# Turning x2 for the convolution: VectorE and transfers for half of it, and the low-rank sums earlier

### Which function is being tuned?

```python
x = x + attn(cond(x, weights, idx), Wq, ..., Wo, bo)      # x: 32 batches, 32 tokens, 512 features
x = x + ffn(cond2(x, log_dt, C, ...), gate, kernel, bias, lora_A, lora_B, ...)

def cond2(u, ...):          # a long convolution over the 512 features, one filter per token position
    y = irfft(rfft(u, n=1024) * rfft(K, n=1024)[None])[..., :512]
    return (y + u * D[:, None]) * mask[:, None, :]

def ffn(x, gate, kernel, bias, lora_A, lora_B, lora_A_shared, lora_B_shared):
    A_eff, B_eff = einsum('bn,nri->bri', gate, lora_A), einsum('bn,nor->bor', gate, lora_B)
    return x @ kernel + bias + (x @ A_eff.T) @ B_eff.T + (x @ A_shared.T) @ B_shared.T
```

### What does the change do?

The groups of x are loaded in another order (0, 2, 4, 6, then 1, 3, 5, 7), so that the half that is complete first holds every second group. After each accumulation of unit 6 VectorE turns that group of x2 in 32x32 blocks into `x2_turn`; sixteen transfers issued by ScalarE bring the blocks to their partitions in `x2p`. TensorE turns the four other groups as before, the last in two parts behind a halved accumulation. `x2p` has another layout: ScalarE's copies write it contiguously, and the convolution reads its weights with a stride of 32 elements. The low-rank sums are turned during unit 6, and their stores and the load of `toep0` are issued ahead of the load of `ffn_raw`.

```diff
+GROUP_AT = (0, 2, 4, 6, 1, 3, 5, 7)
...
-            [("x2p", [P, SEQ, KC, BATCH], F32)])
+            [("x2p", [P, KC, G, BPG, SEQ], F32)])
...
+            [("x2_turn", [P, KC, KC, HG, SEQ], F32)],
...
-                sp.dma_start(x_nat[:, 2 * n:2 * n + 2, :], x_rows[:, 2 * n:2 * n + 2, :]).then_inc(x_in[n], 16)
+                sp.dma_start(x_nat[:, 2 * n:2 * n + 2, :], x_rows[:, GROUP_AT[2 * n]:GROUP_AT[2 * n] + 3:2, :]).then_inc(x_in[n], 16)
...
-            sp.wait_ge(pv_mm, OCT * 8)
-            sp.dma_start(ffn_raw[:], ffn_w.rearrange("(c p) n -> p c n", p=P)).then_inc(ffn_in, 16)
             sp.wait_ge(turned, 2)
             sp.wait_ge(soft, 6 * 7 + 1)
             sp.dma_start(toep0[:], bass.AP(kpad.tensor, 0, [[1, P], [PADL, 16], [1, 512]])).then_inc(toep_in0, 16)
             for c in range(KC):
                 for q in range(4):
                     sp.dma_start(a_scr[quadrant(q), c, :, RANK:], a_turn[quadrant(c), :, q, :]).then_inc(lora_out, 16)
+            sp.wait_ge(pv_mm, OCT * 8)
+            sp.dma_start(ffn_raw[:], ffn_w.rearrange("(c p) n -> p c n", p=P)).then_inc(ffn_in, 16)
             for q in range(4):
                 sp.dma_start(b_scr.rearrange("r g (c q o) -> q r (g c) o", q=4, o=32)[q],
...
             for g in range(G):
-                pool.wait_ge(xt_mm, g + 1)
+                if g < HG:
+                    pool.wait_ge(x2_turned, g + 1)
+                else:
+                    pool.wait_ge(xt_mm, g - 3 if g < 7 else 5)
                 gp.tensor_tensor(acc[:, g, :], acc[:, g, :], fb_rows[:], ALU.add).then_inc(bias_ok, 1)
...
             pe.wait_ge(alo_ok, OCT * 8)
-            for g in range(4):
-                transpose_x2(g)
             project_second(7, 0)
             project_second(7, 1)
+            pe.wait_ge(acc_ok, HG * 7 + 1)
             transpose_x2(4)
             project_second(7, 2)
+            pe.wait_ge(acc_ok, HG * 7 + 2)
             transpose_x2(5)
             project_second(7, 3)
+            pe.wait_ge(acc_ok, HG * 7 + 3)
             transpose_x2(6)
-            transpose_x2(7)
+            pe.wait_ge(acc_ok, HG * 7 + 4)
+            transpose_x2(7, range(0, 2))
+            pe.wait_ge(acc_ok, HG * 7 + 5)
+            pe.wait_ge(x2p_ok, 1)
+            transpose_x2(7, range(2, 4), PV_BANK[0])
...
-                        last = mm(bank(2 + u % 2)[quadrant(q), P * c:FEAT], x2p[:, ch, c, :],
+                        last = mm(bank(2 + u % 2)[quadrant(q), P * c:FEAT], x2p[:, c, :, :, ch].rearrange("p g b -> p (g b)"),
...
-            spin(5, ident[:, :], 7)
-            pe.wait_ge(x2p_ok, G)
+            spin(2, ident[:, :], 7)
+            pe.wait_ge(x2_moved, 16 * BPG * KC)
+            pe.wait_ge(x2p_ok, HG + 1)
             convolve(0)
...
+            act.wait_ge(x2_turned, HG)
+            for b in range(BPG):
+                for k in range(KC):
+                    act.dma_start(x2p[quadrant(k)].rearrange("p c (g e) b s -> p e b (c g) s", e=2)[:, 0, b],
+                                  x2_turn[quadrant(b), k].rearrange("p c g s -> p (c g) s")).then_inc(x2_moved, 16)
...
-            for g in range(G):
-                x2_out(g)
+            for n in range(1, 4):
+                x2_out(n, n + 3)
+            x2_out(4, 7, slice(0, 2))
+            x2_out(5, 7, slice(2, 4), PV_BANK[0])
...
-                if n == 7:
-                    dve.wait_ge(lora, 2 * (2 * NLORA - 1))
-                    v.transpose(a_turn[:]...).then_inc(turned, 1)
-                    v.transpose(b_turn[:]...).then_inc(turned, 1)
-                accumulate(n, (0, 1))
...
+                elif n == 6:
+                    for g in range(HG):
+                        accumulate(n, (g,))
+                        dve.wait_ge(acc_ok, HG * 6 + g + 1)
+                        v.transpose(x2_turn[:, :, :, g, :].rearrange("p k c s -> p c k s"),
+                                    acc[:, g, :].rearrange("p (c k f) -> p c k f", c=KC, k=KC)).then_inc(x2_turned, 1)
+                        if g == 1:
+                            dve.wait_ge(lora, 2 * (2 * NLORA - 1))
+                            v.transpose(a_turn[:]...).then_inc(turned, 1)
+                        if g == 2:
+                            v.transpose(b_turn[:]...).then_inc(turned, 1)
+                else:
+                    accumulate(n, (0, 1, 2))
+
+            for half in range(2):
+                cols = slice(256 * half, 256 * half + 256)
+                if half == 0:
+                    dve.wait_ge(wo_mm, HG * 8)
+                    dve.wait_ge(acc_ok, HG * 6)
+                v.tensor_tensor(acc[:, 7, cols], bank(O_BANK[3])[:, cols], acc[:, 7, cols], ALU.add).then_inc(acc_ok, 1)
```

More of the change, by code:

```diff
@@ L150, in build_program @@
             [("p_blocks", [P, OCT, HG, P], F32)],
-            [("x2p", [P, SEQ, KC, BATCH], F32)])
-        (las_nat, las_t, lbs_nat, lbs_t, kzero), (sm_s, turns, prod), (y_tok, o_stage) = overlay(
+            [("x2p", [P, KC, G, BPG, SEQ], F32)])
+        (las_nat, las_t, lbs_nat, lbs_t, kzero), (sm_s, turns, prod), (x2_turn,), (y_tok, o_stage) = overlay(
             [("las_nat", [P, KC, 32], F32), ("las_t", [P, KC, RANK], F32),
@@ L272, in build_program @@
         mask_ok, x2p_ok, xt_mm = sem("mask_ok"), sem("x2p_ok"), sem("xt_mm")
+        x2_turned, x2_moved = sem("x2_turned"), sem("x2_moved")
         conv_mm, y_ok, ax_mm, axhi_ok, axlo_ok, bhi_ok, blo_ok = (
@@ L413, in _ @@
             for half in (1, 0):
-                sp.dma_start(acc[:, HG * half:HG * half + HG, :], x_rows[:, HG * half:HG * half + HG, :]).then_inc(acc_in[half], 16)
+                sp.dma_start(acc[:, HG * half:HG * half + HG, :], x_rows[:, half:G:2, :]).then_inc(acc_in[half], 16)
             for done in (vq1_out, vq2_out, vk2_out):
@@ L839, in _ @@
                     last = mm(bank(2 + n % 6)[:, P * c:P * c + P], x_nat[:, g, P * c:P * c + P],
-                              mix_w[:, g, :], start=True, stop=True)
+                              mix_w[:, GROUP_AT[g], :], start=True, stop=True)
                 last.then_inc(mix_mm, 1)
@@ L1111, in _, with transpose_x2 @@
                         kern()
[L1113 to L1119, removed]
+            def transpose_x2(g, part=range(KC), to=None):
+                for c in part:
+                    last = nc.tensor.transpose(bank(PV_BANK[g % 4] if to is None else to)[:, P * c:P * c + P], acc[:, g, P * c:P * c + P], ident[:, :])
                 last.then_inc(xt_mm, 1)
@@ L1478, in _, with x2_out @@
                     exp_scores(n + 2)
[L1481 to L1485, removed]
-            for g in range(G):
-                x2_out(g)
+            act.wait_ge(x2_turned, HG)
[3 more added lines that the diff above has]
+                                  x2_turn[quadrant(b), k].rearrange("p c g s -> p (c g) s")).then_inc(x2_moved, 16)
+            def x2_out(n, g, part=slice(0, KC), at=None):
+                act.wait_ge(xt_mm, n)
+                sc.activation(x2p[:, part, GROUP_AT[g], :, :],
+                              bank(PV_BANK[g % 4] if at is None else at).rearrange("p (c b s) -> p c b s", c=KC, b=BPG)[:, part], ACT.Copy).then_inc(x2p_ok, 1)
+            for n in range(1, 4):
+                x2_out(n, n + 3)
+            x2_out(4, 7, slice(0, 2))
+            x2_out(5, 7, slice(2, 4), PV_BANK[0])
             act.wait_ge(ffn_in, 16)
@@ L1874, in _ @@
                     soft_max(n + 2)
-                if n == 7:
-                    dve.wait_ge(lora, 2 * (2 * NLORA - 1))
-                    v.transpose(a_turn[:].rearrange("p g c r -> p (g c) r"), a_sum[:].rearrange("p g (c f) -> p (g c) f", f=32)).then_inc(turned, 1)
-                    v.transpose(b_turn[:].rearrange("p g c o -> p (g c) o"), b_sum[:].rearrange("p g c r -> p (g c) r")).then_inc(turned, 1)
-                accumulate(n, (0, 1))
-                if n % 2 == 1 and n < 7:
-                    split_o(n // 2 + 1, 0)
-                accumulate(n, (2, 3))
+                if n < 6:
+                    accumulate(n, (0, 1))
+                    if n % 2 == 1:
+                        split_o(n // 2 + 1, 0)
+                    accumulate(n, (2, 3))
+                elif n == 6:
[6 more added lines that the diff above has]
+                            dve.wait_ge(lora, 2 * (2 * NLORA - 1))
+                            v.transpose(a_turn[:].rearrange("p g c r -> p (g c) r"),
+                                        a_sum[:].rearrange("p g (c f) -> p (g c) f", f=32)).then_inc(turned, 1)
+                        if g == 2:
+                            v.transpose(b_turn[:].rearrange("p g c o -> p (g c) o"),
+                                        b_sum[:].rearrange("p g c r -> p (g c) r")).then_inc(turned, 1)
+                else:
[6 more added lines that the diff above has]
+                v.tensor_tensor(acc[:, 7, cols], bank(O_BANK[3])[:, cols], acc[:, 7, cols], ALU.add).then_inc(acc_ok, 1)
             dve.wait_ge(fhi_ok, 1)
@@ L1922, in _ @@
```

(2 more changed lines are left out.)

### What did one profiled run look like?

How to read it: one execution, slowest core, us unless ns; L and a number is a source line. 1 busy time by engine, 2 the same in 40 slices (tenths; PEclk the granted TensorE clock), 3 DMA queues, 4 the chain that set the end, 5 groups by cost and what they waited for, 6 DMA issues and landing times.

```text
span 803.7 us, 15196 instructions
## 1 busy us (share of the span) xinstructions
PE 795.6 (99%) x6093; PEld 651.7 (81%) x6093; DVE 643.1 (80%) x646; ACT 332.2 (41%) x374; POOL 520.5 (65%) x451
## 2 busy tenths in 40 slices
PE   9999999999999999999999999999999999999998
PEld 7777888888888888888888888888888888888466
DVE  7799888888888888987889769989899888861442
ACT  4655555555555555572222226322422331322520
POOL 4999887333333333428998995979999999910420
PEclk9999999999999999999999999999999999999999
DMA  7031111111111111304434421456404813418502
GB/s 207 28 85 50 52 52 52 53 52 52 52 52 52 52 52 42 115 2 157 182 139 180 180 105 55 169 79 187 157 1 157 316 61 147 157 50 257 127 18 88
DMA packets 80735, 81.87 MB, mean 102 GB/s; under 512 B 26044, under 2 KB 61212, under 8 KB 78652
## 3 DMA queue, kind: packets, MB, share of 16 engines
q1 hardware_dynamic: 80188, 81.24, 31.2%
q10 hardware_dynamic: 512, 0.13, 0.1%
HBM read 64.97 MB, written 16.40 MB: 101 GB/s over the span
## 4 chain that ended last, share of the span: by engine, by line
PE 91%; DVE 3%; POOL 3%; ACT 2%; DMA 1%; issue 1%; SPq 0%; DVEq 0%; POOLq 0%
PE psum L862 13%; PE psum L864 12%; PE psum L863 12%; PE psum L808 7%; PE psum L810 7%; PE psum L809 7%; PE psum L1061 7%; PE psum L1090 4%; PE psum L1092 4%; PE psum L1091 4%; PE psum L1078 3%; PE psum L1080 3%; PE psum L1079 3%; PE psum L901 3%; PE psum L1149 1%; DMA w_raw<-in_wk 1%
## 5 line engine op out<-in xcount | busy, mean ns | idle before, releaser
L506 POOL TENSOR_TENSOR w_raw<-w_raw 128x256 f32<-128x256 f32 x31 | 45.1, 1454 | 123.1 <-DMA w_raw<-in_wk 122.6
L862 PE MATMUL psum<-t_hi,w_hi 128*128 128x512 f32 x248 | 100.5, 405 | 0.0
L864 PE MATMUL psum<-t_hi,w_lo 128*128 128x512 f32 x248 | 96.5, 389 | 0.0
L863 PE MATMUL psum<-t_lo,w_hi 128*128 128x512 f32 x248 | 96.5, 389 | 0.0
L1370 ACT ACTIVATE sq<-qk_sb 128x1024 f32<-128x1024 f32 x31 | 32.9, 1063 | 140.7 <-issue 127.5
L1637 DVE TENSOR_TENSOR sumsq<-sumsq,sq 128x1024 f32<-128x1024 f32 x62 | 80.2, 1295 | 0.0
L1409 ACT ACTIVATE at_hi<-psum,params 128x512 fp32r<-128x512 f32 x64 | 44.0, 688 | 69.6 <-PE psum L1061 69.6
L862 PE MATMUL psum<-mix_hi,w_hi 128*128 128x512 f32 x186 | 72.5, 390 | 0.2 <-DVE w_lo L1541 0.2
L863 PE MATMUL psum<-mix_lo,w_hi 128*128 128x512 f32 x186 | 72.4, 389 | 0.0
L864 PE MATMUL psum<-mix_hi,w_lo 128*128 128x512 f32 x186 | 72.4, 389 | 0.0
L1541 DVE TENSOR_TENSOR w_lo<-w_raw,w_hi 128x1792 fp32r<-128x1792 f32 x30 | 61.4, 2047 | 1.5 <-ACT w_hi L1246 1.5
(11 more groups left out here) (287 smaller groups left out, 2130.2 us busy)
## 6 DMA issues: line engine op xcount, KB each, us to landing
v_sb<-v_scr_dram SPq DMA_DIRECT2D x6, 2048.0 KB, 7.9
v_scr_dram<-v_sb SPq DMA_DIRECT2D x9, 1024.0 KB, 3.9
w_raw<-in_wq SPq DMA_DIRECT2D x32, 256.0 KB, 2.9
w_raw<-in_wk SPq DMA_DIRECT2D x32, 256.0 KB, 3.2
wv_raw<-in_wv SPq DMA_DIRECT2D x16, 512.0 KB, 4.4
toep<-kpad_dram SPq DMA_DIRECT2D x2, 4096.0 KB, 14.5
wo_raw_a<-in_wo SPq DMA_DIRECT2D x4, 1024.0 KB, 5.2
wo_raw_b<-in_wo SPq DMA_DIRECT2D x4, 1024.0 KB, 5.2
```

The source lines that it names most:

```text
L862: mm(bank(n), wh, hi[:, c, tok], start=(i == 0), stop=False)
L863: mm(bank(n), wh, lo[:, c, tok], start=False, stop=False)
L864: last = mm(bank(n), wl, hi[:, c, tok], start=False, stop=(i == 1))
```

### What were the times without the change?

| | us |
|---|---|
| median of 3 runs | 806.79 (804.92 to 807.19) |
| the profiled execution | 805.49 |
| its span | 803.7 |
| PE busy | 795.6 (99%) |
| DVE busy | 643.1 (80%) |
| POOL busy | 520.5 (65%) |
| ACT busy | 332.2 (41%) |
| chain that ended last, PE's share | 91% |
| granted TensorE clock | 1.00 |

### What happened to the run time?

| | before | changed |
|---|---|---|
| median of 12 runs, us | 806.31 (804.92 to 808.54) | 804.37 (803.62 to 806.52) |
| the profiled execution, us | 805.49 | 806.32 |
| its span, us | 803.7 | 804.2 |
| PE busy, us | 795.6 | 794.2 |
| DVE busy, us | 643.1 | 648.5 |

What follows compares the result with a forecast made beforehand. TensorE was taken to bound the kernel from the last accumulations to the convolution. The sum was 806.8 - 1.75 (transposes) - 0.5 (tail) + 0.2 (bias additions beside ffn_lo) = 804.7 us, range 802.8 to 809.0.

Steps and rivals of the forecast that it cites:

- 1.75 us off for transposes: Before the projection's second half, 16 of TensorE's 32 transposes of x2 leave the chain, saving 1.75 us.
- 0.5 us off for a shorter tail: Behind the last product, a split accumulation, two half transposes and contiguous copies (0.69 us against 1.09) save 0.5 us.
- 0.2 us back for GpSimd's additions: Behind the convolution's start, bias additions begin earlier and may fall beside ffn_lo, costing 0.2 us.
- VectorE's turns: Four added turns of 128x512, about 0.6 us each, in gaps of 1.2 to 2.0 us between accumulations.
- I expect no cost: In the convolution, weights read with a stride were claimed to cost nothing.
- The sixteen transfers: ScalarE issues them from 720 us, 64 KB each; last x2 piece lands near 740 us, 4 us before wanted.
- The way named as strongest to the other side: Transfers take 1.6 us each, last near 749 us, convolution 3 us late: about 809.5 us; slower by over 0.3% had 0.22.
- the early load: The large toep load runs earlier, freeing the DMA engines; low-rank stores and loads fall beside the transfers; no size given.

### Why was the prediction right?

The forecast was 804.7 us: from 806.8 us, 1.75 us off for transposes, 0.5 us off for a shorter tail, 0.2 us back for GpSimd's additions. The changed kernel takes 804.37 us, 2.1 us less than before by the ratio. The direction and the size were right, and so was the largest term. The tail gained 0.3 us more than forecast, and the part behind the convolution's start cost 0.3 us more; that these cancelled is luck. So is part of the match in absolute time, as the 806.8 us were the median of three runs and twelve gave 806.31.

- The main cause: sixteen of TensorE's 32 transposes of x2, the attention's output that the convolution reads, left TensorE's queue where it has no gap; VectorE and sixteen transfers do them in its place. They were put at 1.75 us from one row of the chain. With TensorE turning all groups again and the rest as changed, the stretch from the start of unit 7, the last of the attention, to the convolution grew from 31.69 to 33.41 us: 1.72 us. It is 34.26 us in the kernel before. VectorE's turns were put at 0.6 us each and took 0.71 us, in its gaps.
- The tail behind the last product was put at 0.5 us saved. It went from 2.60 us (746.33 - 743.73) to 1.80 us (746.23 - 744.43), 0.80 us. The cause named, contiguous copies and a split last group, was incomplete: a full copy fell from 1.09 to 0.60 us, but with the new layout alone on the kernel before, the stretch to the convolution lost only 0.12 us, as five warm-up products, ten matmuls in TensorE's own queue, then ended at 746.97 us, after the last copy. The change has two warm-up products in place of five, and the prediction passed over that line of the diff.
- "I expect no cost" from the strided weights failed. A weight load of 32 columns took 162 ns in place of 109, and the stretch from the first convolution matmul to the first low-rank product 24.94 us, against 24.41 us before and 24.27 us when the changed kernel read adjacent elements. About 0.5 us is the stride itself, 2.94 against 2.88 us for each of eight channel blocks. The Trainium skill, "SBUF — State Buffer", section "Door 1: The DMA port swizzle", says that reads which cross to a new 16-byte line at each access pay a penalty, so that four fp32 elements is as far as one can stride for free. The trace agrees: at 32 elements a load is 53 ns longer.
- 0.2 us was taken back for GpSimd's bias additions beside ffn_lo, the VectorE subtraction that prepares the feed-forward's weights. That step failed: they did not fall there, as the bias rows that they wait for landed at 755.7 us, behind the reloads of the low-rank factors, and ffn_lo kept its 2.29 us. They ran into b_lo, the like subtraction for the low-rank factors, which took 2.80 us against 2.28 us with the additions out of the way. But it met them in the kernel before too, and took 2.58 us, so little of this belongs to the change: against the run with adjacent weights, where b_lo is off the chain at 24.27 us, the kernel before lost 0.14 us, and against the one with TensorE turning all groups, at 24.70 us, the changed kernel 0.24 us. What the collision with ffn_lo costs was shown by loading those rows early: ffn_lo took 3.44 us, the stretch behind the convolution's start grew by 0.86 us and the kernel took 805.48 us.
- The sixteen transfers were expected to be issued in about 16 us and to land near 740 us, 4 us before they were wanted, and that held in the main. They were issued in 15.47 us, from 721.73 us. The last issue began at 735.9 us and none took over 7.0 us to land, so all were there by 742.9 us at the latest, 3.3 us before the first convolution matmul, and no row shows a wait for them; unit 7 began 2.47 us late in that execution.
- The way named as strongest to the other side, late transfers that hold the convolution back by 3 us, gave 809.5 us. When the low-rank turns, their stores and the 4 MB Toeplitz load keep their old place, the kernel takes 809.4 us, and the sixteen issues 23.52 us in place of 15.47. That the two figures meet is luck. In its profiled execution (811.04 us) the convolution waited for a transfer, but began only 1.41 us later behind the start of unit 7 than in the changed kernel, where the forecast had it nearly 5 us later. The larger part came behind it: the reload of the low-rank factors was late (2.24 us), and TensorE's granted clock fell after it (2.6 us). The prediction noted that the early load frees the DMA engines. It didn't say that the transfers need this.

As a sum from unit 7 to the end: 1.75 us of transposes and 0.8 us of tail gained, 0.5 us given back between convolution and low-rank products, most of it by the stride; 2.0 us in all.

Left open: what the split last group and the fewer warm-up products are worth one by one, and what the early load, the early stores and the later feed-forward load each do for the transfers. The order in which the groups of x are loaded also changed. In the one execution profiled of the changed kernel unit 7 began 2.47 us late, in four others with that beginning at 712.6 to 713.0 us, in two with the old one at 712.1 and 712.8 us. A cost of some tenths of a microsecond there can't be told from these, and was not tried by itself.

### What carries over to other kernels?

Where one engine is never idle, moving its work to an engine with gaps pays what that work takes in the chain, but a scattered transfer that replaces it needs room on the DMA engines: look for the large loads that run beside it and move them ahead, in the same change. When a convolution or product is fed with a stride in place of adjacent elements, count its weight loads and price the longer ones. When a copy at the end of a chain is shortened, look at what stands second there; warm-up matmuls in the engine's own queue can be it. Work of GpSimd off the path has to be placed in time as well: note which long VectorE operations with two SBUF operands it will fall beside.

### What did the runs show of the hardware?

- Weight loads of 32 fp32 columns took 109 ns (median) from adjacent elements and 162 ns (133 to 217) with a stride of 128 bytes. Loads of 16 columns with that stride took 114 ns in the kernel before.
- A VectorE operation with two SBUF operands that starts beside GpSimd's additions takes longer: b_lo, 2.28 us when apart, took 2.58, 2.80 and 3.43 us, and ffn_lo grew from 2.29 to 3.44 us. One addition takes 10.05 / 8 = 1.26 us, and the loss went with what was left of the addition under way: by estimate from its even spacing, 0.66 us left cost 0.52 us (b_lo in the changed kernel, 765.17 us, additions from 755.76 us), and 1.25 us left cost 1.15 us (ffn_lo with the bias rows early, 746.38 us, additions from 745.11 us). y_tok, which has one operand in PSUM, kept its 0.69 us beside them. The Trainium skill, "SBUF — State Buffer", section "SBUF: two separate sides", describes a port pair shared by VectorE and GpSimd that one operation locks for its whole length while the other waits. The trace agrees: the largest loss is 1.15 us, under one addition, and eight additions with such an operation among them took 12.10 us in place of 10.05.
- A transfer of 64 KB in 128-byte pieces took ScalarE's queue 0.66 us (median) to issue. In the changed kernel six were issued while the 4 MB load was under way (714.45 to 729.85 us), in 8.0 us, the other ten in 7.5 us. With that load issued at 723.97 us and the feed-forward load ahead of it a single issue took up to 6.58 us, and ScalarE did nothing else meanwhile: its first copy of x2 began at 743.76 us in that kernel, when the last issue was over, against 738.50 us in the changed one.
- With the low-rank work in its old place TensorE was busy for 0.89 us between 767.5 and 770 us and for 1.49 us between 770 and 772.5 us. The granted clock then fell to 0.50, the level of 1.2 GHz, and the 64 low-rank products took 6.35 us in place of 3.71, the time they take in the kernel before and in the changed one at a granted clock of 1.00. There a wait cost twice: once itself, and once in the products behind it.
